# One-hot matmuls in place of the first step's two gathers, in an AdaLN and low-rank FFN kernel

### Which function is being tuned?

```python
# x: (128, 32, 512) f32; condition: (128,) ints in 0..15; weights: (16, 32, 32)
W = weights[condition]
h = jnp.einsum('bct,bcd->bdt', x, W)               # each batch mixes its 32 channels
z = jnp.einsum('bsd,od->bso', h, W_ffn) + b        # 512 -> 512
u = jnp.einsum('bsd,edr->ebsr', h, A)              # 8 experts of rank 16
m = jnp.einsum('ebsr,ero,e->bso', u, B, p_scores)
gamma = jnp.minimum(0.5 * norm(z) / (norm(m) + 1e-6), 1.0)
out = x + z + gamma * m
```

### What was edited?

The 64 KB weight table is loaded whole into SBUF, four rows to a partition. TensorE writes the wanted row numbers of both tiles along the free axis into PSUM (the same value in every partition), VectorE compares them with each partition's own row numbers, four comparisons to a tile, and four matmuls of these one-hot matrices with the table give the 128 wanted rows in PSUM; VectorE, not GpSimd, spreads them into `mix`. The gathers made ahead of step 0 are now those of step 1. Memsets move from VectorE to GpSimd. A and bias are loaded by the sync engine once the last chunk of W has landed, then x of step 1, then B. The matmuls of zeros are 2 and 2 in place of 5 and 16. The first product z goes through all that needs only high parts, then the low part of W, and takes the low part of h last.

```diff
-WARM_UP_COND = 5
-WARM_UP_MIX = 16
+WARM_UP_COND = 2
+WARM_UP_CHOICE = 2
...
 sync:
+            sp.dma_start(states_sb[:, :, :], mix_rows.rearrange("(p g) d -> p g d", g=rows_here))\
+                .then_inc(states_in, 16)
             for j in range(TILES):
                 load_x(0, 0, j)
-            sp.wait_ge(x_in[0][TILES - 1], 16)
+            sp.wait_ge(w_in[K - 1], 16)
+            sp.dma_start(a_raw[:, :, :], a_t.rearrange("(k p) r -> p k r", p=P)).then_inc(a_in, 16)
+            sp.dma_start(bias_all[:, :], bias.rearrange("(a o) -> a o", a=1).to_broadcast([P, O]))\
+                .then_inc(bias_in, 16)
+            for j in range(TILES):
+                load_x(1, 1, j)
             sp.dma_start(b_raw[:, :], b_lora).then_inc(b_in, 16)
...
-            for j in range(TILES):
-                load_x(1, 1, j)
 gpsimd:
+            (row numbers by iota, and the memsets that VectorE had)
             for j in range(TILES):
-                gather(j, mix_index[:, j:j + 1])
+                gather(j, mix_index[:, TILES + j:TILES + j + 1])
             pool.wait_ge(block_set, nbatch)
-            for j in range(TILES):
-                spread(0, j)
-                take_index(1, j)
-            for j in range(TILES):
-                pool.wait_ge(mix_done[j], 1)
-                pool.wait_ge(index_done[j], 1)
-                gather(j)
 scalar:
             for k in range(K):
                 load_w(k)
-            act.dma_start(a_raw[:, :, :], a_t.rearrange("(k p) r -> p k r", p=P)).then_inc(a_in, 16)
-            act.dma_start(bias_all[:, :], bias.rearrange("(a o) -> a o", a=1).to_broadcast([P, O]))\
-                .then_inc(bias_in, 16)
 vector:
+            def choose(j, rows):
+                dve.wait_ge(row_cast, 1)
+                dve.wait_ge(wanted_done, 1)
+                for g in rows:
+                    nc.vector.tensor_scalar(chosen[j][:, g, :], m_ps[0][:, j * P:(j + 1) * P], row_f32[:, g:g + 1],
+                                            None, ALU.is_equal).then_inc(chosen_done[j], 1)
+            def first_spread(j):
+                dve.wait_ge(block_set, nbatch)
+                dve.wait_ge(first_rows_done[j], 1)
+                rows_j = m_ps[1][:, j * chan:(j + 1) * chan]
+                nc.vector.tensor_tensor(mix[j][:, :, :], own_block[:, :, :],
+                                        rows_j.unsqueeze(1).to_broadcast([P, nbatch, chan]),
+                                        ALU.mult).then_inc(mix_done[j], 1)
+            choose(0, range(rows_here))
+            choose(1, range(rows_here // 2))
+            first_spread(0)
+            choose(1, range(rows_here // 2, rows_here))
             dve.wait_ge(index_summed, 1)
             nc.vector.tensor_copy(mix_index[:, :], index_ps[:, :]).then_inc(mix_index_done, 1)
+            first_spread(1)
 tensor:
+            for j in range(TILES):
+                at = m_ps[0][:, j * P:(j + 1) * P]
+                nc.tensor.matmul(at, add_row[:, :], chan_bf[:, :, :], start=True, stop=False)
+                last = nc.tensor.matmul(at, chan_mult_row[:, :],
+                                        cond_bf[:, j, :].unsqueeze(2).to_broadcast([1, nbatch, chan]),
+                                        start=False, stop=True)
+            last.then_inc(wanted_done, 1)
...
+            def first_rows(j):
+                pe.wait_ge(states_in, 16)
+                pe.wait_ge(chosen_done[j], rows_here)
+                for g in range(rows_here):
+                    last = nc.tensor.matmul(m_ps[1][:, j * chan:(j + 1) * chan], chosen[j][:, g, :],
+                                            states_sb[:, g, :], start=(g == 0), stop=(g == rows_here - 1))
+                last.then_inc(first_rows_done[j], 1)
-            with pe.Fori(0, WARM_UP_MIX):
+            with pe.Fori(0, WARM_UP_CHOICE):
                 nc.tensor.matmul(z_ps[0][:, :], warm[:, 0:P], warm[:, :], start=True, stop=True)
-            for j in range(TILES):
-                mix_channels(j, 0, 0, 0)
+            first_rows(0)
+            mix_channels(0, 0, 0, 0)
+            first_rows(1)
+            mix_channels(1, 0, 0, 0)
+            def first_product_z():
+                pe.wait_ge(ht_hi_done[0], 1)
+                for k in range(K):
+                    pe.wait_ge(w_hi_done, k + 1)
+                    (ht_hi times w_hi)
+                for k in range(K):
+                    pe.wait_ge(w_lo_done, k + 1)
+                    (ht_hi times w_lo)
+                pe.wait_ge(ht_lo_done[0], 1)
+                for k in range(K):
+                    (ht_lo times w_hi)
```

More of the change, by code:

```diff
@@ L81, in adaln_ffn @@
         mix_index = sb("mix_index", [P, tiles], I32)
+        rows_here = mix_rows.shape[0] // P
+        states_sb = sb("states_sb", [P, rows_here, chan])
+        row_number = sb("row_number", [P, rows_here], I32)
+        row_f32 = sb("row_f32", [P, rows_here])
+        add_row = sb("add_row", [1, P], BF16)
+        chan_mult_row = sb("chan_mult_row", [1, P], BF16)
+        chosen = slots(sb, "chosen", TILES, [P, rows_here, P])
         index_now = slots(sb, "index_now", TILES, [P, 1], I32)
@@ L118, in adaln_ffn @@
         x_in = [slots(sem, f"x_in{par}_", TILES) for par in range(2)]
+        states_in = sem("states_in")
         stored = slots(sem, "stored", TILES)
         warm_set = sem("warm_set")
+        row_numbered = sem("row_numbered")
+        row_cast = sem("row_cast")
+        adders_set = sem("adders_set")
+        wanted_done = sem("wanted_done")
+        chosen_done = slots(sem, "chosen_done", TILES)
+        first_rows_done = slots(sem, "first_rows_done", TILES)
         block_zeroed = sem("block_zeroed")
@@ L218, in _ @@
                 .then_inc(chan_done, 1)
+            nc.gpsimd.iota(row_number[:, :], pattern=[[1, rows_here]], base=0, channel_multiplier=rows_here)\
+                .then_inc(row_numbered, 1)
+            nc.gpsimd.memset(block_rows[:, :, :, :], 0.0).then_inc(rows_zeroed, 1)
+            nc.gpsimd.memset(ones_row[:, :], 1.0).then_inc(ones_set, 1)
+            pool.wait_ge(rows_zeroed, 1)
+            for n in range(nbatch):
+                nc.gpsimd.memset(block_rows[:, n, n, :], float(chan)).then_inc(rows_set, 1)
+            nc.gpsimd.memset(own_block[:, :, :], 0.0).then_inc(block_zeroed, 1)
+            pool.wait_ge(block_zeroed, 1)
+            for n in range(nbatch):
+                nc.gpsimd.memset(own_block[n * chan:(n + 1) * chan, n, :], 1.0).then_inc(block_set, 1)
             def take_index(s, j):
@@ L224, in take_index, with gather @@
                     .then_inc(index_done[j], 1)
-            def gather(j, index=None):
-                index = index_now[j][:, 0:1] if index is None else index
+            def gather(j, index):
                 nc.gpsimd.indirect_dma_start(
@@ L233, in spread @@
             def spread(s, j):
-                pool.wait_ge(mix_row_in[j], 16 * s + 16)
+                pool.wait_ge(mix_row_in[j], 16 * s)
                 wait_freed(pool, h_done[j], s)
@@ L263, in step @@
                         pool.wait_ge(mix_done[j], s + 2)
-                        pool.wait_ge(index_done[j], s + 2)
+                        pool.wait_ge(index_done[j], s + 1)
                 for j in range(TILES):
@@ L273, in step @@
                         for i in range(TILES):
-                            gather(i)
+                            gather(i, index_now[i][:, 0:1])
             pairs(pool, step)
@@ L361, in split_ht @@
                                         ALU.subtract).then_inc(ht_lo_done[j], 1)
-            blocks = [slice(n * chan, (n + 1) * chan) for n in range(nbatch)]
             nc.vector.memset(warm[:, :], 0.0).then_inc(warm_set, 1)
[L365 to L369, removed]
+            nc.vector.memset(add_row[:, :], 1.0).then_inc(adders_set, 1)
@@ L370, in _ @@
+            nc.vector.memset(chan_mult_row[:, :], float(chan)).then_inc(adders_set, 1)
             dve.wait_ge(chan_done, 1)
             nc.vector.tensor_copy(chan_bf[:, :, :], chan_row[:, :, :]).then_inc(chan_cast, 1)
+            dve.wait_ge(row_numbered, 1)
+            nc.vector.tensor_copy(row_f32[:, :], row_number[:, :]).then_inc(row_cast, 1)
             dve.wait_ge(cond_in, 16)
             nc.vector.tensor_copy(cond_bf[:, :, :], cond_row[:, :, :]).then_inc(cond_cast, 1)
-            nc.vector.memset(own_block[:, :, :], 0.0).then_inc(block_zeroed, 1)
+            def choose(j, rows):
[4 more added lines that the diff above has]
+                                            None, ALU.is_equal).then_inc(chosen_done[j], 1)
@@ L376, in _ @@
+            first_spread(0)
+            choose(1, range(rows_here // 2, rows_here))
             dve.wait_ge(index_summed, 1)
             nc.vector.tensor_copy(mix_index[:, :], index_ps[:, :]).then_inc(mix_index_done, 1)
-            dve.wait_ge(block_zeroed, 1)
-            for n, at in enumerate(blocks):
-                nc.vector.memset(own_block[at, n, :], 1.0).then_inc(block_set, 1)
```

(39 more changed lines are left out.)

### Where does the old version spend its time?

One profiled execution on the slowest core, in us unless ns is written; L12 is line 12 of the kernel. 1 busy time (PEld: TensorE's weight loads), 2 busy tenths in 40 slices (PEclk: granted clock), 3 DMA queues, 4 the chain that ended last, 5 costly groups with the idle time before them and its releaser, 6 DMA issues.

```text
span 180.8 us, 3332 instructions
## 1 busy us (share of the span) xinstructions
PE 172.0 (95%) x954; PEld 143.7 (79%) x954; DVE 93.9 (52%) x230; ACT 75.3 (42%) x247; POOL 91.5 (51%) x131
## 2 busy tenths in 40 slices
PE   7969999999999999999999999999999999999960
PEld 2358888898988888898888888898988888888840
DVE  3436463553738464563738464563738464563733
ACT  4433243636333353635333353635333353635331
POOL 1465647548272746547272746647272746522202
PEclk9999999999999999999999999999999999999996
DMA  6950233233423433233413432231423433230303
GB/s 196 309 144 4 69 116 118 65 120 83 160 65 116 123 117 108 73 116 73 167 65 116 122 117 86 97 116 68 172 65 116 120 113 100 84 120 4 116 0 116
DMA packets 11776, 19.22 MB, mean 106 GB/s; under 512 B 1785, under 2 KB 2810, under 8 KB 11770
## 3 DMA queue, kind: packets, MB, share of 16 engines
q1 hardware_dynamic: 9498, 17.04, 28.2%
q10 hardware_dynamic: 1248, 1.57, 2.7%
q0 software_dynamic: 1024, 0.53, 1.2%
HBM read 10.75 MB, written 8.39 MB: 106 GB/s over the span
## 4 chain that ended last, share of the span: by engine, by line
PE 86%; issue 6%; DMA 3%; DVE 1%; POOL 1%; POOLq 1%; ACT 1%; DVEq 0%
PE z_ps L494 16%; PE z_ps L498 16%; PE z_ps L496 16%; PE h_ps L461 15%; PE u_ps L508 4%; PE u_ps L509 4%; PE u_ps L510 4%; PE m_ps L521 4%; PE m_ps L522 4%; PE m_ps L523 4%; DMA mix_row<-in_cond_w,mix_index 3%; PE z_ps L468 1%; POOLq L48 1%; POOL resid L270 1%; DVE out_sb L429 0%
## 5 line engine op out<-in xcount | busy, mean ns | idle before, releaser
L270 POOL TENSOR_TENSOR resid<-z_sb,x_sb 128x512 f32<-128x512 f32 x32 | 41.1, 1285 | 71.4 <-DVE z_sb L409 71.4
L314 ACT ACTIVATE z_squares<-z_sb 128x512 f32<-128x512 f32 x32 | 20.2, 630 | 89.3 <-DVE z_sb L409 89.3
L494 PE MATMUL z_ps<-w_hi,ht_hi 128*128 128x512 f32 x128 | 51.9, 406 | 0.6 <-issue 0.6
L498 PE MATMUL z_ps<-w_hi,ht_lo 128*128 128x512 f32 x128 | 50.7, 396 | 0.0
L496 PE MATMUL z_ps<-w_lo,ht_hi 128*128 128x512 f32 x128 | 50.7, 396 | 0.0
L461 PE MATMUL h_ps<-mix,x_sb 128*128 128x128 f32 x256 | 33.6, 275 | 0.9 <-POOL mix L238 0.9
L461 PEld LDWEIGHTS h_ps<-mix,x_sb 128*128 128x128 f32 x256 | 32.1, 191 | 2.5 <-issue 1.1
L409 DVE TENSOR_TENSOR z_sb<-z_ps,bias_all 128x512 f32<-128x512 f32 x32 | 22.0, 686 | 21.9 <-PE z_ps L498 21.9
L228 POOL DMA_INDIRECT mix_row<-in_cond_w,index_now x30 | 29.6, 986 | 6.9 <-issue 4.7
L494 PEld LDWEIGHTS z_ps<-w_hi,ht_hi 128*128 128x128 f32 x128 | 24.1, 188 | 5.8 <-issue 0.7
L498 PEld LDWEIGHTS z_ps<-w_hi,ht_lo 128*128 128x128 f32 x128 | 24.1, 188 | 5.8
(11 more groups left out here) (48 smaller groups left out, 168.0 us busy)
## 6 DMA issues: line engine op xcount, KB each, us to landing
x_sb<-in_x SPq DMA_DIRECT2D x32, 256.0 KB, 2.6
out<-out_sb SPq DMA_DIRECT2D x32, 256.0 KB, 2.0
w_raw<-in_w_t ACTq DMA_DIRECT2D x4, 256.0 KB, 4.8
mix_row<-in_cond_w,index_now POOLq DMA_INDIRECT x30, 2.6
a_raw<-in_a_t ACTq DMA_DIRECT2D x1, 256.0 KB, 6.3
bias_all<-in_bias ACTq DMA_DIRECT2D x1, 256.0 KB, 6.5
b_raw<-in_b_lora SPq DMA_DIRECT2D x1, 256.0 KB, 2.9
mix_row<-in_cond_w,mix_index POOLq DMA_INDIRECT x2, 4.9
```

The costliest lines, as they stand in the source:

```text
L270: nc.gpsimd.tensor_tensor(resid[j][:, :], z_sb[j][:, :], x_sb[par][j][:, :], ALU.add)\
L494: nc.tensor.matmul(z_ps[j][:, :], ht_hi[:, k, rows_j], w_hi[:, k, :], start=(k == 0), stop=False)
L498: last = nc.tensor.matmul(z_ps[j][:, :], ht_lo[:, k, rows_j], w_hi[:, k, :], start=False, stop=(k == K - 1))
```

### What were the times without the change?

| what | value |
|---|---|
| time, median of 3 runs | 181.95 us (181.67 to 182.08) |
| the profiled execution, its own time | 182.58 us |
| its span in the profile | 180.8 us |
| TensorE (PE) busy | 172.0 us, 95% |
| VectorE (DVE) busy | 93.9 us, 52% |
| GpSimd (POOL) busy | 91.5 us, 51% |
| ScalarE (ACT) busy | 75.3 us, 42% |
| granted TensorE clock, mean | 0.99 |

### What was predicted before the run?

TensorE, gapless once step 0's product z starts, was taken as the bound, so only that start could move: 4.6 us earlier, less 0.4 for late loads and 0.8 for slower matmuls, net 3.4 of 181.95: 178.5 us, range 177.1 to 180.3.

### What happened to the run time?

New time over old: 1.0109, so slower.

The changed kernel takes 184.22 us (median of 4 runs, 183.31 to 184.82) against 182.01 us of the kernel before (median of 4 runs): ratio 1.0109, 95% interval 1.0084 to 1.0134. It is slower by 1.1%, where a gain of 3.4 us was forecast. The profiled execution took 184.03 us with a span of 182.2 us; that of before took 182.58 us with a span of 180.8 us. So the two traces show 1.4 us of the 2.0 us: that of before is of an execution longer than any of the four timed ones. Executions over 1.5% above the fastest of the same kernel count as a slow state and stay out of every ratio: one of the ten with ten zeros (187.72 us) and three of the twelve with both repairs (186.46 to 186.52 us).

A forecast was written before the change was run, and what follows sets the result against it.

The forecast's parts named there:

- a gain of 3.4 us: Whole kernel: product z starting 4.6 us earlier, less 0.4 and 0.8 us, net 3.4 us of 181.95.
- the gather leaves the chain: Before step 0's first product: the 5.48 us gather drops out of the chain, first mix ready near 5.2 us.
- ScalarE's casts: Start, ScalarE: last casts of W end near 7.8 us instead of 8.83; h's cast, queued behind, takes 0.59 us more.
- 0.8 us for fewer zeros in front: Step 0: with 14 fewer warm-up matmuls, mixing and first z matmuls may run slower for a while, costing 0.8 us.
- the prediction's rival: TensorE, little used 3 to 8 us, half speed through mixing, z and u: adds 6.4 against 4.6, 183.8 us; slower 0.04.
- that product z starts as soon as the cast of h is done: Step 0: product z can start at about 8.5 us, without waiting for the low part of h, 4.6 us earlier.
- gapless from product z on: TensorE, busy 95% of the span, has no gaps once step 0's first product starts; only that start can change.
- The late loads: Step 0: A near 9.5 us, just in time for product u; b near 12.5 us uses slack; 0.4 us for both.

The follow-up runs named there:

- both repairs: The changed kernel with 10 matmuls of zeros ahead of the first choice in place of 2 and its new SBUF tiles allocated last: 182.17 us, ratio 1.0004.

### Why was the prediction wrong?

**The main cause.** In the changed kernel TensorE does the whole first step up to product z at half its rate, because the matmuls of zeros that had brought it to the full rate in time were cut from 5 and 16 to 2 and 2. The mixing of one tile takes 2.04 us instead of about 1.0, and a 512-column matmul 0.43 us instead of 0.23, until about 15.6 us (about 14.7 with the loads of A and bias put back and 16.7 with the new tiles allocated last; estimates from the time that four such matmuls take). Of the engine's two levels, 1.2 and 2.4 GHz, 0.43 us is the lower (512 columns / 0.43 us = 1.19 columns a ns) and 0.23 us must be the higher (2.2 a ns). This is read from the pitch of the matmuls, the time from the start of one to the start of the next; the clock column of the profile says 1.00 in every stretch up to 48 us. With 10 zeros in place of the second 2, and nothing else changed, the kernel went from 184.22 to 182.71 us (ratio to the kernel before 1.0039, interval 1.0012 to 1.0066, for 1.0109, 1.0084 to 1.0134) though its choice matmuls started 3.0 us later; from their start to the end of product z it took 7.95 us in place of 12.6. Cutting the zeros alone in the kernel before made it 1.5 us slower (183.84 us).

**The second cause.** The change puts its new SBUF tiles ahead of older ones and so moves these. Product u's matmuls then come every 119 ns instead of 117, a step takes 10.236 us instead of 10.194, and the run 0.6 to 0.7 us more. The kernel before with the same room left empty took 182.99 us (ratio 1.0034, interval 1.0018 to 1.0050) and showed the same longer step; in the changed kernel with these tiles allocated last (183.57 us) the step was back at 10.192. With both repairs it took 182.17 us, level with the kernel before.

**Right: the gather leaves the chain.** The prediction took the 5.48 us gather out of the chain, and it is out. The first mixing matrix was to be ready near 5.2 us, though. The four comparisons took 1.14 us (3.06 to 4.20) where 0.8 was reckoned, the choice matmuls could start at 4.34 us, took 1.90 us at half rate, and the matrix was ready at 6.63.

**Half right: ScalarE's casts.** Without A and bias ahead of them the last casts of W were to end 1.0 us sooner, near 7.8 us, and the cast of h at 8.5. Against the changed kernel with these loads put back they do end 1.06 us sooner (8.38 for 9.44), but only 0.45 us sooner than in the kernel before (8.83). The cast of h didn't stand behind them: it waited 0.46 us more, for the mixing, and ended at 9.44.

**Wrong, the step that failed: 0.8 us for fewer zeros in front.** The prediction took 0.8 us off its gain for mixing and the first z matmuls running slower for a while. The term is 4.65 us: 3.64 us up to the start of product z (8.61 us in the changed kernel from the start of the choice, 4.97 with ten zeros) and 1.0 us in product z (3.99 for 2.98). The mechanism was named, and at full length it was the prediction's rival: half rate through mixing, product z and product u, 6.4 us, ending at 183.8 us. That came within 0.4 us of the result, in part by luck. Of the 4.65 us, 1.83 are in the two mixings, 1.81 in the choice matmuls, which neither sum priced, and 1.01 in product z, where the rival had about 3; product u, put at 1.4 us more, ran at full rate (1.45 us for 1.40). So some 3.4 us too much in products z and u nearly cancelled what the rival left out: 1.8 us in the choice, 0.8 for the order on TensorE and 0.6 for the moved tiles. Nor was TensorE little used, the rival's condition: it was busy for 1.73 us of the 2 us from 4 us on and for 1.46 of the next, and stayed at the lower rate. The rival should have been the likeliest case, since the choice adds sixteen records of TensorE work to what is done at the low rate and the change removes most of the zeros ahead of it. The Trainium skill says of this, in "TensorE: Matmul & The Clock Gate", Part 1 (The HAM clock gate), that "the default state is throttled, and activity releases the throttle". The traces agree: 0.43 us for 512 columns, at 1.2 GHz, is what every kernel with few zeros shows up to 14 us or later. The cost of a choice follows the rate too: eight records take 0.82 us at full rate and 1.56 to 1.90 at the low one. The Trainium skill gives, on the same page under "LDWEIGHTS (loading the stationary operand)", columns / 1.2, which for 128 columns makes 107 ns, as the time of a weight load. That is near the pitch of these records at full rate (0.82 us for eight, 103 ns each) and not at the low one (195 to 238 ns); the weight loads' own records last longer, 192 ns at full rate and 333 at the low one (medians), and the measured numbers decide.

**Wrong as well: that product z starts as soon as the cast of h is done.** The sum set its start at 8.5 us by ScalarE alone and never asked when TensorE gets there. On TensorE, in program order, the second tile's choice, the hand-off to VectorE and the second mixing stand ahead of it. With ten zeros, at the full rate, choice, hand-off and mixing of both tiles take 4.97 us (7.35 to 12.32). Started at 4.34 us that would have put product z at 9.3 us, an estimate that no run tested: 0.8 later than forecast. At the low rate they take 8.61 us, and product z starts at 12.95.

**Not foreseen: the moved tiles.** The prediction called TensorE gapless from product z on, so that the change could act only on the start. It is gapless, but its matmuls don't keep their pace: their instructions are the same, their addresses aren't.

**The late loads.** 0.4 us were set aside for A and B, and weren't needed. In the changed kernel product u started with no wait for A, and VectorE waited 0.24 us for B's load, off the chain. With these loads put back as before the kernel took 183.74 us, and its choice and product z started at the same times to 0.01 us; the gain of 0.5 us is no larger than the intervals allow. In the kernel with ten zeros another order does bind: VectorE's split of W waits behind its part in the second choice (10.96 to 13.45 us), A's comes after it, and product u stood about 0.1 us for it.

**Account.** Against the forecast, the terms are 3.85 us for the low rate (4.65 for 0.8), 0.8 for the order on TensorE, 0.6 for the moved tiles and 0.4 back for the loads: 4.85 us. The two traces lie 4.8 us from it (1.4 us slower, where 3.4 faster was forecast). The measured loss is 2.0 us (ratio 1.0109), of which 1.3 us go with ten zeros, 0.7 us with the tiles allocated last, and 0.0 is left with both; by the intervals the first two hold within some 0.6 us, the last within 0.4. Ten zeros hold the choice back by 3.0 us, so that product z starts at 12.3 us, only 0.8 sooner than in the kernel before. Whether fewer would do, or tile 0's product z ahead of the second choice, wasn't tried.

### What carries over to other kernels?

Matmuls of zeros at the start are part of the path they precede: when a change shortens a wait that they filled, price everything behind it at half rate, new work included, until a trace shows the pitch fall, and compare the pitch of equal matmuls, since the clock column can say 1.00 all the while. When an operation's input comes early, ask also when its engine reaches it in program order. Allocate new tiles behind the old ones, or test the old kernel with the room left empty, before a difference in untouched steps is given to the change itself.

### What did the runs show that was not expected?

- The place of tiles in SBUF changed TensorE's pace: 12 matmuls of 256 columns in 1.43 us in place of 1.40, in every step, with the same instructions, both ways (in the kernel before with the room added, in the changed one with it moved away). The products of 512 columns kept their pitch of 0.234 us, and a mixing its 0.89. Product u's weights (the high and low parts of A) stand ahead of the new tiles and didn't move; of what it reads only the high and low parts of h did, the operand that streams through. Why their address matters isn't known.
- The moment at which the rate rises varies between near-equal starts: with choice and product z at the same times to 0.01 us, the second four z matmuls took 1.36 us in the changed kernel, 0.98 us with the loads put back and 1.71 us with the tiles last. That moves the start of step 1 between 18.02 and 18.86 us. There is one trace of each, so whether it is chance or goes with what differs between the kernels isn't shown, and one trace is a poor measure of such a change.
- Ten zeros don't always do: two of that kernel's ten executions took 183.92 and 184.42 us, with a mean granted clock of 0.980 and 0.981 where the others have 0.990 to 0.994, and one of the twelve with both repairs 183.75 us at 0.983. Four more of these 22 took 186.46 to 187.72 us at 0.994 or 0.995, while no execution of any kernel without ten zeros took more than 184.82 us. No trace shows one of the seven, so where they lost the time stays open; the repair is level with the kernel before in the median and less steady.
